# Cross-attention's value results of two query heads side by side in one strip of one bank

**Profile.** The page is one execution under the profiler, slowest core; times in us unless marked ns, Lnnn a source line. Parts: engine busy times, 40 slices in busy tenths (PEclk is TensorE's granted clock), DMA queues, the critical chain, the costliest instruction groups (busy, mean ns, idle before and its releaser), DMA issues. The chain is left out here.

```text
span 822.2 us, 19613 instructions
## 1 busy us (share of the span) xinstructions
PE 754.9 (92%) x7442; PEld 497.1 (60%) x7442; DVE 520.6 (63%) x1191; ACT 489.4 (60%) x914; POOL 310.4 (38%) x480
## 2 busy tenths in 40 slices
PE   6888999999999999998789899989999999999993
PEld 4454555555555555554546455667887878878652
DVE  3347688888888888875469775754444444444353
ACT  2345677777777877774345554545555556555343
POOL 3124345555555555554201871003232232232222
PEclk9998899999999999999999999999999999999997
DMA  4333121323132332100035774412332332323321
GB/s 126 92 78 47 33 46 47 78 48 78 46 80 46 78 47 47 28 14 14 2 107 162 232 247 149 162 56 40 52 46 47 47 49 50 47 46 46 66 96 64
DMA packets 72264, 59.38 MB, mean 72 GB/s; under 512 B 43248, under 2 KB 67056, under 8 KB 72176
## 3 DMA queue, kind: packets, MB, share of 16 engines
q1 hardware_dynamic: 65024, 48.79, 23.7%
q0 software_dynamic: 7152, 9.34, 6.9%
HBM read 31.04 MB, written 18.68 MB: 60 GB/s over the span
## 5 line engine op out<-in xcount | busy, mean ns | idle before, releaser
L1405 POOL DMA_INDIRECT acc<-y_sb,xin x39 | 60.5, 1552 | 216.5 <-ACT y_sb L1473 216.5
L1726 PE MATMUL ps<-wr,xr_hi 128*128 x624 | 129.3, 299 | 0.0
L1444 ACT ACTIVATE th<-ps 128x384 f32<-128x384 f32 (+1 forms) x118 | 58.0, 491 | 109.9 <-PE ps L1726 105.0
L1726 PE MATMUL ps<-xg_hi,wsh 128*128 128x512 f16 x320 | 102.7, 383 | 4.8 <-DVE xg_lo L1591 4.8
L707 DVE TENSOR_REDUCE a_qs<-ps 128x4 f16<-128x512 f32 x128 | 84.8, 688 | 18.1 <-PE ps L968 18.0
L707 DVE TENSOR_REDUCE c_qs<-ps 128x4 f16<-128x512 f32 x128 | 84.3, 694 | 16.2 <-PE ps L968 14.9
L1726 PE MATMUL ps<-wr,xr_lo 128*128 x312 | 93.4, 299 | 0.0
L551 ACT ACTIVATE a_pt<-ps 128x512 f32<-128x512 f32 x128 | 74.8, 596 | 26.0 <-PE ps L985 23.2
L1598 DVE SCALAR_TENSOR_TENSOR th<-th,ps 128x384 f32<-128x384 f32 (+1 forms) x118 | 65.3, 553 | 34.2 <-ACT th L1444 34.1
L551 ACT ACTIVATE c_pt<-ps 128x512 f32<-128x512 f32 x128 | 69.8, 602 | 18.2 <-PE ps L985 17.6
L1685 DVE COPY ht<-ps 128x512 f16<-128x512 f16 x39 | 16.6, 425 | 93.7 <-PE ps L1805 93.7
(11 more groups left out here) (207 smaller groups left out, 1689.8 us busy)
## 6 DMA issues: line engine op xcount, KB each, us to landing
wst<-in_wx SPq DMA_DIRECT2D x30, 640.0 KB, 4.7
xs<-zero SPq DMA_DIRECT2D x13, 387.0 KB, 4.6
xin<-xs SPq DMA_DIRECT2D x39, 129.0 KB, 2.1
acc<-x_row SPq DMA_DIRECT2D x4, 512.0 KB, 4.1
x_row<-acc SPq DMA_DIRECT2D x8, 256.0 KB, 5.0
out<-x_row SPq DMA_DIRECT2D x8, 256.0 KB, 2.1
x_row<-in_x SPq DMA_DIRECT2D x1, 1536.0 KB, 8.7
wst<-in_wqkvT SPq DMA_DIRECT2D x1, 768.0 KB, 5.0
```

Source lines behind the costliest of these rows:

```text
L1405: pool.indirect_dma_start(acc, bass.IndirectOffsetOnAxis(ap=row, axis=0), y_sb[:, n % 2, :], None, compute_op=ALU.add).then_inc(f_acc, 16)
L1444: act.activation(th[:, k % 2, 0:n], gate[:, k % 2, 0:n], ACT.Silu, scale=1.0 / WSCALE).then_inc(f_th, 1)
L1726: ins = pe.matmul(o, l[x], r[y], start=(first and n == 0), stop=(last and n == m - 1), skip_group_check=not (first and last))
```

**Old kernel.**

| what | value |
|---|---|
| median time | 823.73 us |
| the profiled execution's span | 822.2 us |
| PE busy | 754.9 us (92%) |
| DVE busy | 520.6 us (63%) |
| ACT busy | 489.4 us (60%) |
| POOL busy | 310.4 us (38%) |
| PE busy in 174 to 216 us, inside the attention pipeline | 39.55 of 42 us |

**Computes.**

```python
# cross-attention: GRP = 4 query heads share one key/value head, D = 8
qh = q.reshape(B, S, KV, G, D).transpose(0, 2, 3, 1, 4)
kh = k.reshape(B, S, KV, D).transpose(0, 2, 1, 3)
vh = v.reshape(B, S, KV, D).transpose(0, 2, 1, 3)
scores = jnp.einsum('bkgsd,bktd->bkgst', qh, kh) / scale
weights = softmax(scores)
out = jnp.einsum('bkgst,bktd->bkgsd', weights, vh)
out = out.transpose(0, 3, 1, 2, 4).reshape(B, S, E)

x = layernorm(x + self_attention(x))
x = layernorm(x + cross_attention(x, ctx_512, ctx_512))
x = layernorm(x + experts(x))
```

**Patch.** The value slots of cross-attention are laid out twice: in the first copy the 8 values and the one stand in the first 9 columns of a slot, in the second 9 columns further. For each key/value head two value products of 256 columns (two query heads each) now accumulate in the same 32 partitions, the first with the first copy, the second with the second copy, so that two query heads' results stand side by side in one strip. All results of a batch fit in bank 6. One ACT copy and four transposes follow, all in the next iteration where the second half was handled before. `cbk` now comes first in bank 6's ring, and bank 7's ring loses `cpv1` and `cbk1`.

```diff
+PAIR = KV * SLOTS + SD + 1
...
-    (1, (("apv0", 2, 0), ("abk0", 2, 0), ("cpv0", 4, 0), ("cbk0", 4, 0))),
-    (1, (("yT", 3, 0), ("cbk1", 5, 0), ("out", 3, 0), ("apv1", 2, 0), ("abk1", 2, 0), ("gm", 2, 0), ("cpv1", 4, 0))),
+    (1, (("cbk", 5, 0), ("apv0", 2, 0), ("abk0", 2, 0), ("cpv", 4, 0))),
+    (1, (("yT", 3, 0), ("out", 3, 0), ("apv1", 2, 0), ("abk1", 2, 0), ("gm", 2, 0))),
...
+        C.v, C.ot = sb("c_v", [P, 2 * PAIR]), sb("c_ot", [P, 1, 512])
+        pair_v = C.v[:].rearrange("p (w x) -> p w x", w=2)[:, :, 0:KV * SLOTS].rearrange("p w (g s) -> p w g s", s=SLOTS)
...
-                pool.tensor_copy(C.v[:, :, 0:SD], ctx_all[:, b, :].rearrange("p (g d) -> p g d", d=SD)
-                                 ).then_inc(C.s_vin, 1)
+                pool.tensor_copy(pair_v[:, :, :, 0:SD], ctx_all[:, b, :].rearrange("p (g d) -> p g d", d=SD)
+                                 .unsqueeze(1).to_broadcast([P, 2, KV, SD])).then_inc(C.s_vin, 1)
...
+            def cross_ot_in(b):
+
+                act.wait_ge(C.s_pv, 2 * b + 2)
+                act.activation(C.ot[:, 0, :], C.m[:, 0, :], ACT.Copy).then_inc(C.s_ot[0], 1)
...
                 if live(n - 5):
-                    ot_in(C, n - 5, 1)
+                    cross_ot_in(n - 5)
...
-                if live(n - 4):
-                    ot_in(C, n - 4, 0)
...
-                dve.wait_ge(C.s_backT, 2 * b + 2)
-                dve.reciprocal(C.rd[:], C.m.rearrange("p k (n s) -> p (k n) s", s=SLOTS)[:, :, SD]).then_inc(C.s_rd, 1)
+                dve.wait_ge(C.s_backT, b + 1)
+                dve.reciprocal(C.rd[:].rearrange("p (n w) -> p n w", w=2),
+                               C.m[:, 0, :].rearrange("p (n s) -> p n s", s=SLOTS)[:, :, SD:2 * SD + 2:SD + 1]
+                               ).then_inc(C.s_rd, 1)
...
-                for k in range(2):
-                    o = C.m[:, k, :].rearrange("p (i g d) -> p i g d", i=4, g=4)[:, :, :, 0:SD]
-                    dve.tensor_tensor(C.t1[:, k * P:(k + 1) * P].rearrange("p (g i d) -> p i g d", g=4, i=4), o,
-                                      C.rd[:, 16 * k:16 * k + 16].rearrange("p (i g) -> p i g", i=4).unsqueeze(3)
-                                      .to_broadcast([P, 4, 4, SD]), ALU.mult).then_inc(C.s_mix, 1)
+                for w in range(2):
+                    o = C.m[:, 0, :].rearrange("p (i g s) -> p i g s", i=2, g=KV)[:, :, :, w * (SD + 1):w * (SD + 1) + SD]
+                    dve.tensor_tensor(C.t1[:].rearrange("p (g w i d) -> p w i g d", g=KV, w=2, i=2)[:, w], o,
+                                      C.rd[:].rearrange("p (i g w) -> p w i g", i=2, w=2)[:, w].unsqueeze(3)
+                                      .to_broadcast([P, 2, KV, SD]), ALU.mult).then_inc(C.s_mix, 1)
...
-                turns.wait(pe, f"cpv{k}", b)
-                for g in range(4):
-                    ins = pe.matmul(
-                        C.m[32 * g:32 * g + 32, k, :].rearrange("p (i n) -> p i n", i=4),
-                        C.v[:, 4 * k + g, :], C.pt[:, 4 * k:4 * k + 4, g, :], start=True, stop=True)
+                if k == 0:
+                    turns.wait(pe, "cpv", b)
+                for w in range(2):
+                    for g in range(4):
+                        v = KV * SLOTS * w + SLOTS * (4 * k + g)
+                        ins = pe.matmul(
+                            C.m[32 * g:32 * g + 32, 0, :].rearrange("p (i k n) -> p k i n", i=2, k=2)[:, k],
+                            C.v[:, v:v + SLOTS], C.pt[:, 4 * k + 2 * w:4 * k + 2 * w + 2, g, :],
+                            start=w == 0, stop=w == 1, skip_group_check=True)
                 ins.then_inc(C.s_pv, 1)
...
                 if live(n - 5):
-                    back_T(C, n - 5, 1)
+                    back_T(C, n - 5, 0)
...
-                if live(n - 4):
-                    back_T(C, n - 4, 0)
```

More of the change, by code:

```diff
@@ L144, in build, with attention_tiles @@
         lam_pr, lam_s, lam = sb("lam_pr", [P, 2, HEADS]), sb("lam_s", [P, 2]), sb("lam", [P, 1])
-        def attention_tiles(p, vheads):
+        def attention_tiles(p):
             t = Attention()
@@ L151, in attention_tiles @@
             t.kt = sb(p + "kt", [P, 2, NC, P], F16)
-            t.v = sb(p + "v", [P, vheads, SLOTS])
             t.pt = sb(p + "pt", [P, FILLS, NI, P])
-            t.ot = sb(p + "ot", [P, 2, 512])
             t.rd = sb(p + "rd", [P, SUB])
@@ L171, in build @@
         x1_ready, x2_ready = sem("x1_ready"), sem("x2_ready")
-        A = attention_tiles("a_", HEADS)
-        C = attention_tiles("c_", KV)
+        A = attention_tiles("a_")
+        C = attention_tiles("c_")
+        A.v, A.ot = sb("a_v", [P, HEADS, SLOTS]), sb("a_ot", [P, 2, 512])
+        C.v, C.ot = sb("c_v", [P, 2 * PAIR]), sb("c_ot", [P, 1, 512])
+        pair_v = C.v[:].rearrange("p (w x) -> p w x", w=2)[:, :, 0:KV * SLOTS].rearrange("p w (g s) -> p w g s", s=SLOTS)
         a_one, c_one, a_out = ps[:, 4, :], ps[:, 5, :], ps[:, 7, :]
@@ L240, in build @@
             "cqT": (C.s_qm_in, 1), "cre": (C.s_reqt, 1), "x2T": (A.s_x2lo, 1), "rt": (A.s_lgc, 1),
-            "apv0": (A.s_ot[0], 1), "apv1": (A.s_ot[1], 1), "cpv0": (C.s_ot[0], 1), "cpv1": (C.s_ot[1], 1),
-            "abk0": (A.s_mix, 2), "abk1": (A.s_mix, 2), "cbk0": (C.s_mix, 2), "cbk1": (C.s_mix, 2),
+            "apv0": (A.s_ot[0], 1), "apv1": (A.s_ot[1], 1), "cpv": (C.s_ot[0], 1),
+            "abk0": (A.s_mix, 2), "abk1": (A.s_mix, 2), "cbk": (C.s_mix, 2),
             "gm": (A.s_g2, 1), "yT": (A.s_ylo, 1), "out": (A.s_add, 1)})
@@ L336, in _ @@
             pool.memset(A.v[:, :, 16:17], 1.0).then_inc(s_pset, 1)
-            pool.memset(C.v[:, :, SD:SD + 1], 1.0).then_inc(s_pset, 1)
+            pool.memset(pair_v[:, :, :, SD:SD + 1], 1.0).then_inc(s_pset, 1)
             pool.memset(zero[:], 0.0).then_inc(s_pset, 1)
@@ L1020, in back_T @@
                 pe.wait_ge(t.s_ot[k], b + 1)
-                turns.wait(pe, ("abk" if t is A else "cbk") + str(k), b)
+                turns.wait(pe, f"abk{k}" if t is A else "cbk", b)
                 for j in range(4):
```

**Predicted.** TensorE was taken to bound the attention pipeline, with a DVE, TensorE and ACT chain at each iteration's end. Gains of 0 to 0.15 us over sixteen iterations, 0 to 2.4 us, gave 822.6 us, range 818.5 to 825.0.

**Effect.** The edit cost 3.6% of the run time.

The changed kernel took 856.31 us (median of four runs, 848.12 to 871.73) against 823.95 us for the kernel before (median of four). The ratio is 1.0361, 95% interval 1.0296 to 1.0426; it is taken over fast runs alone and leaves out the slow one of 871.73 us, without which the median is 853.78 us. The kernel is slower by 3.6%, outside the predicted range.

What follows compares the result with a forecast made beforehand.

Steps and rivals of the forecast that it cites:

- The removed transposes are filler: At the iteration's end: four of eight back transposes run during ACT's queries copy; removing them lengthens TensorE's a_qt wait, gaining nothing.
- The wait for a_g: Before the second value group: its 0.38 us wait goes, the group ends 0.4 us sooner, handed back waiting for DVE's product.
- The value products cost nothing more: In cross-attention's value groups: eight 256-column products replace four of 512, with no cost added; 0.97 us against 1.07 us.
- The sum: Over the attention iterations: 0 to 0.15 us gained in each, 0 to 2.4 us over sixteen, mostly in the draining iterations.
- The step that failed: At the iteration's end: removing the four back transposes, 226.55 to 227.21, only lengthens the wait for a_qt, gaining nothing.
- The strongest way to another side: DVE chain not tight: 0.4 or 0.66 us off each iteration, 6 to 10 us, about 815 us; faster by over 0.3%, chance 0.31.
- the slower side: In the new ring order: a bank is held longer, priced at 826 us; slower by over 0.3%, chance 0.10.

**Why the prediction was wrong.**

The main cause of the measured outcome: the change took away TensorE work that stood in a wait, and with the wait open TensorE's clock falls from 2.4 to 1.2 GHz in seven of the steady iterations, each then 4.1 to 5.6 us longer, 34.5 us in sum. The two profiled spans differ by 34.5 us as well; 32.9 us of that had come by about the end of the steady iterations, so the falls are nearly the whole difference. Four transposes of the identity put in the removed ones' place, and nothing else, gave 825.7 us in place of 856.3, with the kernel before at 826.9 us beside it. The same four real transposes taken out of that place in the kernel before, and done in the middle of the iteration, brought it from 826.9 to 852.3 us or more in each of four runs.

- *The removed transposes are filler behind which TensorE waits for ACT's copy of the queries, so their removal moves nothing.* Right as to the order of work, and shown: the wait grew from 0.19 to 0.78 us, and an iteration at full clock takes 21.19 us against 21.22 us.
- *The wait for a_g (0.38 us, for the bank from which DVE reads self-attention's group mean) before the second group of value products goes, and comes back as a wait for DVE's rotary product.* Right: 0.39 us, ahead of the queries' turn.
- *The value products cost nothing more.* Right: sixteen instructions take 1.07 us as eight did, and the kernel before with its products in halves took 826.2 us, ratio 1.0004.
- *The sum is 0 to 0.15 us gained per iteration.* At full clock 0.03 us was gained. The sum as a whole missed, by one term that it didn't hold.
- *The step that failed*: that taking the four transposes away "lengthens TensorE's wait for a_qt and moves nothing". It was reasoned that a wait off the critical path is free, with the clock taken as given. The trace before had the clue: in the fill of the pipeline, where TensorE waits more, it was busy 7.95 of 10 us from 70 to 80 us at a mean clock of 0.74, and from 80 to 90 us the mean clock was 0.58 while TensorE was busy throughout. With the change two waits near each other, of 0.38 and 0.19 us, became 0.39 and 0.78 us, and in seven of twelve iterations the clock wasn't held. The sum had no term for that; the runs put it at 34.5 us.
- *The strongest way to another side* was named as a gain of 6 to 10 us, and the slower side was priced at 826 us by a bank held longer. Neither happened: the changed kernel's list of waits has none for a bank that wasn't there before, and the slower side came from the clock, 32 us above the time before where 2 were priced.

The traces show two levels only, 1.00 and 0.50 of full speed, and the Trainium skill, page "TensorE: Matmul & The Clock Gate", section "Part 1: The HAM clock gate (the "warmup" mystery)", says the same: 1.2 GHz and 2.4 GHz, set by how busy TensorE has lately been. Its section "A second HAM failure mode: psum-queue depth-cycling" tells of a kernel whose short idle times between groups of products were frequent enough for the clock to swing between the two. The trace agrees: no wait of more than 0.78 us stands ahead of the seven falls that were read here.

What stays open: why the clock falls in seven of the steady iterations and not in the other five, which show the same waits; and whether the sum of the waits or the one of 0.78 us counts. A wait of 0.85 us in the middle of one iteration of the kernel before, where TensorE was busy 91% of the iteration as in the changed kernel, brought no fall, nor did one of 0.82 us in the kernel with the filler in the removed transposes' place. So neither the length of one wait nor the iteration's busy share looks like the answer by itself, but these are two cases only. With the filler placed 1.4 us earlier, ahead of the queries' turn, the wait of 0.39 us was gone and that of 0.78 us stayed; the kernel took 835.6 us, ratio 1.0132 (1.0073 to 1.0192), with four falls. Falls thus come without the short wait too; that the short one adds to them is suggested by four falls against seven, in one profiled execution of each. The ACT copy that the change saves was not tried by itself; with the filler at the end it is still saved, and the ratio there is 0.9989 (0.9951 to 1.0027).

**What to carry to other kernels.**

In a pipeline where TensorE fills most of an iteration, work that stands in a wait isn't free to remove: it may be what holds the clock (here 34.5 us in the steady iterations). Before pricing such a removal at zero, add the wait that it opens to its neighbours' and read the clock line of stretches that already have such waits. If useful work is taken out of such a place, put other work in it. Useful work moved there from the full stretch should do as well, but no run here tried that; this kernel with idle transposes in the hole ran at the time of before.

**What the runs showed of the hardware.**

- Waits of 0.39 and 0.78 us, whose ends are 1.7 us apart, were followed by the fall to 1.2 GHz 1.0 to 2.7 us later in seven of twelve iterations. Waits of 0.38 and 0.19 us, whose ends are 2.7 us apart, were not, in any of the iterations of the kernel before from 100 to 355 us, nor were 0.39 and 0.19 us, 1.7 us apart, with the hole filled.
- In the changed kernel a fall lasted 10.2 to 13.7 us although TensorE was busy throughout it; with the transposes moved or the filler early some lasted only 6.8 or 3.4 us. In the changed kernel's iterations a fall of 10.2 us cost 4.1 us of time and one of 13.7 us cost 5.4 to 5.6 us, about 0.40 us for each microsecond at half clock. Over the whole span it was 0.33 us, worked out from the mean clocks: the changed kernel has 103 us more at 1.2 GHz than before and took 34.5 us longer, and the early filler has 27 us more and took 9.2 us longer.
- The two kernels with the most falls scatter: 852 to 890 us with the transposes moved, 848 to 872 us with the change, in four runs each. With the hole filled it was 817 to 829 us in ten runs, with the filler early 834 to 838 us in four, and before 820 to 836 us in nineteen. The mean clock goes with the time: 0.939 at 848.1 us and 0.905 at 871.7 us for the changed kernel.
